# Router columns carried by the shared gate's third piece, and routing from shifted logits

## The edit

The router's 16 columns are placed behind the 352 columns of the shared gate's weight, so that the third gate piece (96 columns wide before) is 128 wide and its rows 96 to 111 are the logits of 512 tokens, turned. ScalarE copies these rows to SBUF, and four transposes put them back in the old place. The third piece moves a block ahead of the other two. The choice of two experts works on logits minus their maximum, before the exponential; the count of the last block stands ahead of its two up pieces; the slot's base is put into the running count, and both choices are placed in one go.

```diff
-    m.s_gate, m.s_up = a.take(KC, FF), a.take(KC, FF)
+    m.s_gate, m.s_up = a.take(KC, FF + 32), a.take(KC, FF)
...
         def up(b, i):
...
-            for half, w in enumerate((m.s_gate, m.s_up)):
+            at = FM[i][0]
+            if i == 2:
+                pe.wait_ge(turn_taken[1], turns.through("final", b))
+            for half, (w, width) in enumerate(((m.s_gate, P), (m.s_up, FM[i][1]))):
...
-        def make_logits(b):
-            pe.wait_ge(turn_taken[1], turns.through("final", b))
+        def turn_logits(b):
+            pe.wait_ge(logits_kept, b + 1)
             for c in range(2):
                 pe.wait_ge(out_taken[c], outs.before("logits", b))
                 for t in range(2):
-                    at = b * BT + (2 * c + t) * P
-                    for k in range(KC):
-                        last = pe.matmul(ps_out[:, c, t * E_:t * E_ + E_], m.h_even[:, k, at:at + P], m.router[:, k, 0:E_],
-                                         start=k == 0, stop=k == KC - 1)
+                    at = (2 * c + t) * P
+                    last = pe.transpose(ps_out[:, c, t * E_:t * E_ + E_], narrow[96:96 + E_, at:at + P], m.ident[96:96 + E_, 96:96 + E_],
+                                        tile_position=(96, 0))
                 last.then_inc(out_made[c], 1)
...
                 (2, mix_gate), (2, mix_value), (5, lambda b: up(b, 1)), (3, lambda b: project_keys(b, 1)), (5, count),
-                (3, lambda b: spread(b, 1)), (4, turn_final), (1, turn_attended), (4, make_logits),
-                (5, lambda b: up(b, 2)), (3, delta_out), (2, turn_mixed), (5, down), (4, lambda b: up(b, 0)),
+                (3, lambda b: spread(b, 1)), (4, turn_final), (1, turn_attended),
+                (4, lambda b: up(b, 2)), (3, delta_out), (4, turn_logits), (2, turn_mixed), (5, down), (4, lambda b: up(b, 0)),
...
         turn_final(7)
-        make_logits(7)
-        up(6, 2)
+        up(7, 2)
+        turn_logits(7)
         down(6)
         count(7)
         up(7, 0)
         up(7, 1)
-        up(7, 2)
         down(7)
...
         def open_up(b, i):
+            if i == 2:
+                if b:
+                    act.wait_ge(out_made[1], outs.through("logits", b - 1))
+                act.activation(narrow[96:96 + E_], ps_turn[96:96 + E_, 0], ACT.Copy).then_inc(logits_kept, 1)
             act.activation(silu[0:width], ps_turn[0:width, 0], ACT.Sigmoid).then_inc(opened, 1)
...
         def take_logits(b):
...
             then(dve.tensor_reduce(top, logits, AX.X, ALU.max))
-            dve.tensor_tensor(shifted, logits, wide(top), ALU.subtract).then_inc(maxed, 1)
+            then(dve.tensor_tensor(shifted, logits, wide(top), ALU.subtract))
+            best1 = m.h_wide[:, b * TT:b * TT + TT, D + 1]
+            then(dve.scalar_tensor_tensor(rank, shifted, 0.0, rows(backward), ALU.is_equal, ALU.mult))
+            then(dve.tensor_reduce(best1, rank, AX.X, ALU.max))
+            then(dve.tensor_tensor(chosen[:, 0], rows(backward), wide(best1), ALU.is_equal))
+            then(dve.scalar_tensor_tensor(left, chosen[:, 0], -BIG, shifted, ALU.mult, ALU.add))
+            then(dve.tensor_reduce(second, left, AX.X, ALU.max))
+            then(dve.tensor_tensor(hit, left, wide(second), ALU.is_equal))
+            dve.sem_inc(maxed, 1)
+            then(dve.tensor_tensor(rank, hit, rows(backward), ALU.mult))
+            then(dve.tensor_reduce(best2, rank, AX.X, ALU.max))
+            then(dve.tensor_tensor(chosen[:, 1], rows(backward), wide(best2), ALU.is_equal))
+            dve.tensor_tensor(mask, chosen[:, 0], chosen[:, 1], ALU.add).then_inc(masked, 1)
 
         def choose(b):
             dve.wait_ge(exped, b + 1)
-            then(dve.tensor_reduce(total, expd, AX.X, ALU.add))
...
-            dve.tensor_copy(tags[:, :, D + 1], best1).then_inc(marked, 1)
+            then(dve.tensor_reduce(total, shifted, AX.X, ALU.add))
+            then(dve.scalar_tensor_tensor(den, total, 1e-9, second, ALU.mult, ALU.add))
+            then(dve.tensor_scalar(den, den, 1.0, None, ALU.add))
...
+            then(dve.reciprocal(tags[:, :, D + 2], den))
+            dve.tensor_tensor(tags[:, :, D + 3], second, tags[:, :, D + 2], ALU.mult).then_inc(marked, 1)
...
         staged([(6, add_shared), (5, lambda b: hide(b, 0)), (1, add_attended), (4, add_delta), (3, lambda b: scan(b, 0)),
                 (5, choose), (2, combine), (5, lambda b: hide(b, 1)), (5, find_places), (3, lambda b: scan(b, 1)),
-                (4, take_logits), (5, lambda b: hide(b, 2)), (3, residual), (1, mix), (1, mix_again)])
+                (4, lambda b: hide(b, 2)), (3, residual), (4, take_logits), (1, mix), (1, mix_again)])
...
         find_places(6)
+        hide(7, 2)
         take_logits(7)
-        hide(6, 2)
-        choose(7)
         add_shared(6)
         find_places(7)
+        choose(7)
         hide(7, 0)
         hide(7, 1)
-        hide(7, 2)
         add_shared(7)
...
         def scatter(b):
...
-            pool.wait_ge(marked, 3 * b + 3)
+            pool.wait_ge(marked, b + 1)
+            pool.wait_ge(placed, b + 1)
```

More of the change, by code:

```diff
@@ L165, in place_weights @@
     m.spread = a.take(KC, P)
-    m.router = a.take(KC, 32)
-    m.s_gate, m.s_up = a.take(KC, FF), a.take(KC, FF)
+    m.s_gate, m.s_up = a.take(KC, FF + 32), a.take(KC, FF)
     m.s_down = a.take(len(FM), D)
@@ L208, in weights @@
         (m.w_o, "woT"), (m.w_r, "W_rT"), (m.w_k, "W_kT"), (m.w_v, "W_vT"), (m.l1_k, "L1_attn_Wk"), (m.l1_q, "L1_attn_Wq"),
-        (m.l1_v, "L1_attn_Wv"), (m.l1_narrow[:, :, 32:32 + NH], "L1_attn_Wbeta"), (m.l1_o, "L1_attn_Wo"), (m.router, "router_wide"),
-        (m.s_gate, "L1_ffn_sw_gate"), (m.s_up, "L1_ffn_sw_up"))]
+        (m.l1_v, "L1_attn_Wv"), (m.l1_narrow[:, :, 32:32 + NH], "L1_attn_Wbeta"), (m.l1_o, "L1_attn_Wo"),
+        (m.s_gate, "gate_and_router"), (m.s_up, "L1_ffn_sw_up"))]
     table += [(m.s_down[:, 0:2], m.ins["L1_ffn_sw_down"][0:2 * P].rearrange("(k p) n -> p k n", p=P)),
@@ L833 @@
 CLEARED_BEHIND = range(3, 3 + CLEARINGS)
-WEIGHTS_BEHIND = {25: (0, 4), 26: (4, 9), 27: (9, 14), 28: (14, 18), 29: (18, 22)}
+WEIGHTS_BEHIND = {25: (0, 4), 26: (4, 9), 27: (9, 14), 28: (14, 18), 29: (18, 21)}
 BLOCKS = NG * NB
@@ L1325, in tokens_programs @@
     turns = Uses("attended0 mixed0 attended1",
-                 "up14 final5 up24 mixed7 up05 up15 final6 up25 up06 up16 final7 up26 up07 up17 up27",
-                 up1=5, final=4, attended=1, up2=5, mixed=2, up0=4)
+                 "up14 final5 up25 mixed7 up05 up15 final6 up26 up06 up16 final7 up27 up07 up17",
+                 up1=5, final=4, attended=1, up2=4, mixed=2, up0=4)
+    ups = [entry for entry in turns.order if entry[0].startswith("up")]
     outs = Uses("attend0 attend1 gate0 value0 attend2",
-                 "gate7 value7 count4 logits5 delta6 down4 count5 logits6 delta7 down5 count6 logits7 down6 count7 down7",
-                 gate=2, value=2, count=5, logits=4, delta=3, down=5, attend=0)
+                 "gate7 value7 count4 delta6 logits5 down4 count5 delta7 logits6 down5 count6 logits7 down6 count7 down7",
+                 gate=2, value=2, count=5, delta=3, logits=4, down=5, attend=0)
     banks = Uses("keys0",
@@ L1345, in tokens_programs @@
     silu = a.take(BT)
+    hidden_last = [hidden[:, 2], m.values_flat[:, NT * D:NT * D + BT]]
     assert a.at <= m.wide_at
@@ L1369, in tokens_programs @@
     tail = Carver(m.arena, m.free_at)
-    logits, shifted, prob, hit, rank, one1, one2 = (tail.take(TT, E_) for _ in range(7))
-    expd = left = shifted
-    pos, over, dest, pick_ = (a.take(TT, E_) for _ in range(4))
+    logits, left = tail.take(TT, E_), tail.take(TT, E_)
+    shifted_and_second = tail.take(TT, E_ + 1)
+    shifted, second = shifted_and_second[:, :, 0:E_], shifted_and_second[:, :, E_]
+    picks, chosen = tail.take(2, TT, E_), tail.take(2, TT, E_)
+    hit, rank = picks[:, 0], picks[:, 1]
+    pos, over, dest = (a.take(TT, E_) for _ in range(3))
     totals, running, earlier, keep = (a.take(E_, TT) for _ in range(4))
     taken_so_far = a.take(E_, 1)
-    top, total, inv, best1, best2, v1, v2 = (a.take(TT) for _ in range(7))
-    den, place = a.take(2, TT), a.take(2, TT)
+    top, total, den, best2 = (a.take(TT) for _ in range(4))
+    place = a.take(2, TT)
     token = tail.take(NT)
@@ L1380, in tokens_programs @@
     lower_f, ones_f = silu[:, 0:P], silu[:, P:2 * P]
-    backward, slot_base = a.take(E_), a.take(E_)
+    backward, slot_end = a.take(E_), a.take(E_)
     raw = a.take(2, CT, 4)
@@ L1398, in tokens_programs @@
                                                          sem("x_added"), sem("x_done"))
-    erow_scaled, erow = sem("erow_scaled"), sem("erow")
+    erow_scaled, erow, logits_kept = sem("erow_scaled"), sem("erow"), sem("logits_kept")
     weighted, wchain, cleared = sem("weighted"), sem("wchain"), sem("cleared")
@@ L1448, in sync @@
         for dst, name in ((lower_f, "earlier"), (keep.rearrange("p e t -> p (e t)"), "keep_run"),
```

(91 more changed lines are left out.)

## What the kernel has to compute

```python
logits = x_tokens @ router_w + router_b
probs = jax.nn.softmax(logits, axis=-1)
vals, idx = jax.lax.top_k(probs, K)                                # K = 2
vals = vals / (jnp.sum(vals, axis=-1, keepdims=True) + 1e-09)
oh_e = jax.nn.one_hot(idx_flat, E, dtype=x.dtype)
pos = (jnp.cumsum(oh_e, axis=0) * oh_e).sum(axis=1) - 1            # place of a token in its expert
within = (pos < C)                                                 # C = 640
expert_inputs = zeros((E, C, d)).at[idx_flat, pos_c].add(x_pair)   # scatter
expert_outputs = jax.vmap(_mlp)(expert_inputs, w_gate, w_up, w_down)
return x + _mlp(x, sw_gate, sw_up, sw_down) + output_tokens        # shared MLP: 256 -> 352 -> 256
```

## The kernel as it stood

| what | us |
|---|---|
| median of 3 runs (lowest, highest) | 2085.54 (2085.16, 2089.19) |
| profiled execution, its own time | 2089.36 |
| its span | 2087.6 |
| TensorE busy in the span | 1922.7 (92%) |
| VectorE busy | 1705.8 (82%) |
| ScalarE busy | 1430.8 (69%) |
| GpSimd busy | 1020.7 (49%) |

### Profiler output for the unedited kernel

The page is one execution under the profiler, slowest core; times in us unless marked ns, Lnnn a source line. Parts: engine busy times, 40 slices in busy tenths (PEclk is TensorE's granted clock), DMA queues, the critical chain, the costliest instruction groups (busy, mean ns, idle before and its releaser), DMA issues. The chain is left out here.

```text
span 2087.6 us, 30169 instructions
## 1 busy us (share of the span) xinstructions
PE 1922.7 (92%) x10235; PEld 801.0 (38%) x10235; DVE 1705.8 (82%) x2498; ACT 1430.8 (69%) x1962; POOL 1020.7 (49%) x875
## 2 busy tenths in 40 slices
PE   7889999989999989999899999889999978999997
PEld 4442221222222222222222211456666545777775
DVE  6769999999999999999999999757898874443443
ACT  5669999999999999999999999545544531112111
POOL 4764654445444344544454444344674562433434
PEclk9999999999999999999999999999999988999999
DMA  6653221225312043312022010210100114544541
GB/s 214 199 179 62 54 58 33 52 46 114 56 41 52 22 101 66 69 42 51 22 74 78 29 39 32 56 40 21 51 31 11 51 34 142 123 110 100 125 108 25
DMA packets 117917, 146.82 MB, mean 70 GB/s; under 512 B 26233, under 2 KB 97746, under 8 KB 117072
## 3 DMA queue, kind: packets, MB, share of 16 engines
q1 hardware_dynamic: 103184, 130.97, 23.2%
q0 software_dynamic: 14592, 14.08, 3.8%
HBM read 105.24 MB, written 55.08 MB: 77 GB/s over the span
## 5 line engine op out<-in xcount | busy, mean ns | idle before, releaser
L2511 DVE SCALAR_TENSOR_TENSOR arena<-ps,arena 128x1024 f32<-128x1024 f32 (+1 forms) x1072 | 1138.7, 1130 | 40.5 <-ACT arena L2488 32.0
L2488 ACT ACTIVATE arena<-ps 128x1024 f32<-128x1024 f32 (+1 forms) x1207 | 1039.1, 929 | 86.1 <-PE ps L2436 75.5
L2436 PE MATMUL ps<-arena 128*128 128x512 bf16 (+3 forms) x2304 | 605.1, 366 | 83.9 <-DVE arena L2511 66.7
L2452 PE MATMUL ps<-arena,values 128*32 128x512 f32 (+3 forms) x4608 | 565.7, 568 | 2.9 <-ACT arena L2477 2.5
L2530 POOL TENSOR_SCALAR arena<-arena 128x512 f32<-128x512 f32 x135 | 259.5, 1922 | 427.7 <-ACT arena L2493 427.7
L2436 PEld LDWEIGHTS ps<-arena 128*128 128x128 bf16 x2304 | 154.2, 97 | 703.9 <-DVE arena L2511 533.3
L2272 POOL DMA_INDIRECT out<-values,slot_ids x80 | 124.1, 1552 | 213.3 <-DVE values L2138 187.1
L1836 ACT ACTIVATE arena<-ps 128x320 f32<-128x320 f32 x64 | 28.0, 438 | 227.5 <-PE ps L1658 227.5
L2452 PEld LDWEIGHTS ps<-arena,values 128*32 128x32 f32 x4608 | 94.1, 108 | 231.4 <-issue 184.9
L2533 POOL TENSOR_TENSOR arena<-arena 128x512 f32<-128x512 f32 x135 | 172.8, 1280 | 11.2
L2550 POOL TENSOR_SCALAR_AFFINE_SELECT arena<-arena 128x512 f32<-128x512 f32 (+2 forms) x142 | 80.4, 592 | 164.0 <-DVE arena L2511 163.9
(11 more groups left out here) (212 smaller groups left out, 1881.2 us busy)
## 6 DMA issues: line engine op xcount, KB each, us to landing
arena<-parts_dram SPq DMA_DIRECT2D x320, 64.0 KB, 2.3
parts_dram<-arena SPq DMA_DIRECT2D x32, 384.0 KB, 3.0
arena<-parts_dram SPq DMA_DIRECT2D x24, 512.0 KB, 7.6
arena<-in_gate_and_up SPq DMA_DIRECT2D x16, 704.0 KB, 4.2
slots_in_dram<-in_empty_slots SPq DMA_DIRECT2D x20, 520.0 KB, 4.2
arena<-slots_in_dram SPq DMA_DIRECT2D x16, 650.0 KB, 4.9
arena<-inverses_dram SPq DMA_DIRECT2D x32, 256.0 KB
attn_dram<-arena SPq DMA_DIRECT2D x32, 256.0 KB, 2.2
```

The source lines that it names most:

```text
L2436: last = pe.matmul(ps_s[:, unit.bank + i, p.at:p.at + p.width], m.k_stack[:, group.g % 2 * HG + p.head, p.kt * P:p.kt * P + P], q_stack[:, ...
L2452: last = pe.matmul(ps_o[32 * p.head:32 * p.head + 32, p.w0:p.w0 + p.width], m.values_flat[:, at:at + 32], probs[:, job.at % PROB_BANKS, p. ...
L2488: act.activation(probs[:, unit.slot:unit.slot + n], ps_s[:, unit.bank:unit.bank + n], ACT.Exp, scale=1.0 / DH ** 0.5).then_inc(exped, 1)
L2511: dve.scalar_tensor_tensor(p, ps_s[:, unit.bank:unit.bank + n], 0.0, p, ALU.not_equal, ALU.mult).then_inc(bank, 1)
```

## Forecast, written ahead of the run

The prediction took TensorE to set the token stage's pace and GpSimd's queue to limit the closing's gain. Some 7 us over seven blocks plus 4 us in the closing made 11 us less: 2074.5 us, range 2066 to 2083.

## Timing with the edit

The edit hardly moved the run time (+0.49%).

The changed kernel takes 2097.57 us (median of 5 runs, 2096.64 to 2099.53) against 2086.81 us before (5 runs, 2085.16 to 2089.43): 1.0049 times the time, 95% interval 1.0036 to 1.0062. It is slower by 10.8 us, where 11 us less had been forecast. The span of the profiled execution is 2095.9 us against 2087.6.

The account below looks back on a forecast made before the run.

Parts of the forecast that it names:

- TensorE sets the pace: Middle of the token stage: TensorE busy throughout, VectorE at 95%, so work taken from TensorE counts unless a new wait replaces it.
- VectorE loses ten small operations a block: Token stage: ten operations of about 0.23 us with as little between them go, some 2.3 us; VectorE will not limit.
- the router's matmuls leave 1.5 us a block: TensorE, per block: 2.15 us of matmuls go, 0.6 us of transposes come; 0.4 us more lost waiting for the turned norm.
- GpSimd lets 4 us of the closing through: Closing: TensorE gains more than GpSimd's queue passes; scatters can only move up by their 4.42 us wait, counted as 4 us.
- The way to the other side: Logits' road and ten VectorE operations before the mix cost TensorE net 2.5 us in six steps, closing nothing: 2100 us; slower 0.05.

## Afterwards

### Why the time went up

The main cause is the place of VectorE's picks, the ten operations that choose two experts for each token. Left in the old place for blocks 0 to 4, with the rest of the change kept (they choose from the exponentials there, with two operations a block more), they make the kernel 6.7 us faster (2090.85 us against 2097.57). With the router's own matmuls and the old order of the pieces, the fewer operations took 2082.31 us where they had stood before, and 2097.48 us when the picks (and the logits' matmuls) stood behind the residual: 15.2 us for the move of both. In both pairs the same wait comes and goes: TensorE's next attention product waits for VectorE to add the shared MLP's output and free the bank, 5.7 us from 1400 to 1600 us in the changed kernel, 4.6 in the kernel with the moved routing alone, none with the picks put back in the changed kernel and 0.2 with the fewer operations in their old place.

In the place given to them the picks of each of the first four blocks took VectorE 5.9 to 6.1 us, instead of the 2.6 that ten operations of 0.23 us with their gaps of 0.03 take. Their neighbour in time is GpSimd, with operations of 2 us one behind the other, and an operation of VectorE that reads two operands from SBUF stood until GpSimd's was over: 1.80 and 2.04 us instead of 0.23, ending 0.1 us after it. The last two lines of the picks took 13.8 us in 8 blocks, where 16 operations of 0.23 us are 3.7. The Trainium skill, page "SBUF — State Buffer", section "Who interferes with whom", states that a VectorE instruction with two SBUF inputs contends with a GpSimd instruction that reads SBUF, and that on trn2 a reduction never contends. Its section "Summary: rules for kernel authors" states that the second one to issue blocks fully until the first finishes. This trace agrees: the 1.80 us operation began 0.28 us behind GpSimd's, the 2.04 us one 0.03 us behind, and the reduction between the picks kept its 0.22 us beside the same GpSimd operation. A part of this holding is older: in the kernel before, the adding's two wide operations met the same GpSimd operations and took 2.43 and 2.90 us in a step.

Point by point:

- That TensorE sets the pace, so that work taken from it counts as long as no new wait takes its place: the condition failed. In two stretches of 20 us in mid-stage TensorE was busy throughout before, and for 16.9 and 17.8 us after, and the steps became longer.
- That VectorE loses ten small operations a block, some 2.3 us, "so it will not become the new limit": this is the step that failed. The number of operations was right, and so was their price as long as they stand where the old choice stood (0.23 us each; with the gaps of 0.03 between them ten make 2.6 us, not 2.3; at most 0.29 us each in the step looked at, with the picks put back). The new choice left there makes the kernel 4.3 us faster, though with two operations a block more (2082.31 against 2086.65). But the sum took operations away from VectorE's total; ten of those left were moved ahead of an adding on which TensorE waits, at a place where VectorE was 95% busy and GpSimd holds up some of them. TensorE's next product then waited for VectorE three times, 5.7 us in all, from 1400 to 1600 us. The four steps from the fourth to the eighth of the `mix_keys` products took 192.6 us instead of 186.4. By estimate it would be 190.9 instead of 181.3 at TensorE's full clock, as some 10.2 us of these steps ran at half of it in the trace before and 3.4 us in the trace after, with TensorE busy.
- That the router's matmuls leave 1.5 us a block, less 0.4 for the wait they had filled: the work was sized rightly (0.56 us of transposes a block), the waits were not. From the norm's first transpose to the start of the shared MLP's last product TensorE took 13.2 us after (1460.06 to 1473.27, and as long in the next two steps), with the picks moved or put back. Before, three steps took 13.9, 12.2 (1500.56 to 1512.74) and 13.0 us, the first with 3.4 us at the lower clock in it; with the fewer operations alone, three steps took 12.2 us each. After, the third piece waits 0.35 us for ScalarE, the transposes 0.56 us for the residual, which frees their bank, and the product 0.78 us for the logits' reading, which now stands behind the residual's statistics. So a saving of 1.1 us a step was a loss of 1.0 against the kernel with the fewer operations, and of 0.2 against the mean of the three steps before. It does not take the third piece ahead to lose most of this: with the router's own matmuls moved behind the delta product, and the old pieces, this stretch took 13.1 us.
- That GpSimd lets 4 us of the closing through: that GpSimd's queue is the bound came out, as its scatters ran without a gap at the end and TensorE waited 4.29 us for the rows. The closing took 5.1 us less, but that this is the worth of its new order is not shown, and that it is near 4 is in part luck. One third piece (3.65 us) had gone to an earlier step. With the picks of blocks 0 to 4 put back and the new order kept, the closing took 134.8 us, 2.1 less than before, and TensorE waited 6.04 us for the rows; with the fewer operations alone and the old order it took 134.8 us too.
- The way to the other side named the logits' road and ten operations ahead of the next block's mix, at 2100 us. The time came near that. Its mechanism was near too, but it was not the mix: with the picks put behind the mixes the kernel took 2097.35 us, and TensorE still waited 5.5 us for the adding behind both. No run put the picks behind the adding in the same step.

From the kernel before to the changed one this makes a sum: fewer operations -4.3 us; the new road of the logits with the piece ahead, the new closing and the picks of blocks 5 to 7 +8.5 (2090.85 less 2082.31); the picks moved for blocks 0 to 4 +6.7; together 10.9. The middle term is the largest, and it was not taken apart by runs. It depends on the other: with the picks already moved, the rest of the change added nothing (2097.48 us with the moved routing alone, 2097.57 with all). The traces show where a part of it lies: the same four steps took 180.5 us with the fewer operations alone and 184.4 with the rest of the change and the picks put back, both at the full clock throughout, and some 190.9 by the estimate in the changed kernel. So the new road costs 3.9 us there, 1.0 us a step, and the picks' place by estimate 6.5 us.

### What to carry to other kernels

When work moves along an engine's program order, price what stands behind it, not the engine's total: find the next instruction that frees a bank or a buffer for the engine that sets the pace, and find out how much later it comes by the operations put ahead of it. Here the adding came 6.0 us later, counted from the first logit, and a step became by estimate 1.6 us longer. Look also at what the neighbouring engines run at the new place. An experiment that puts a thing back must leave its followers where they are: here, with an exponential that went along, putting the picks back gained nothing (2097.41 us); with it left in place, 6.7 us.

### What the runs showed of the hardware that was not expected

A VectorE operation of 0.23 us with two SBUF operands took up to 2.04 us beside a GpSimd operation of 1.99 us, while one-operand reductions in the same stretch kept their 0.22 us. Moving ScalarE's exponential of 0.26 us by some places moved a table load of 1.28 us into the road of TensorE's turned norm, which then waited up to 1.9 us a step, and another ahead of a sigmoid, for which VectorE then waited up to 4.4 us instead of 3.1.
